# A selective scan whose unit becomes 4 states x 32 channels: replicas of delta and u kept over four sets of states, B replicated by PE once in four units

## The chip, the cores and the metric

The kernel runs on one core of one Trainium2 chip. Five engines work side by side, each through its own list of instructions in program order: PE (matmuls), DVE (vector operations, scans), ACT (activations), POOL (elementwise work, no access to PSUM) and SP (which here only issues DMAs). They wait for one another through semaphores. The metric is the time of one execution on the device in microseconds; lower is better.

## The reference

For each of 8 sequences of 1024 steps and 128 channels the input is normalised over the channels. Two selective scans with 16 states per channel run over the result, one forwards and one backwards, each with its own weights; their sum is multiplied by silu of a three-layer network with weights of +1 and -1, and added to the input. The scan is h[l] = exp(delta[l] A) h[l-1] + delta[l] B[l] x[l], the network 256 to 512 to 512 to 128 with relu between, all in fp32.

```python
def _selective_scan(x, x_proj_w, dt_proj_w, dt_proj_b, A_log, Dp):
    A = -jnp.exp(A_log)
    dbc = jnp.einsum('bld,nd->bln', x, x_proj_w)
    delta, Bm, Cm = jnp.split(dbc, [DT_RANK, DT_RANK + D_STATE], axis=-1)
    delta = jax.nn.softplus(jnp.einsum('blr,dr->bld', delta, dt_proj_w) + dt_proj_b)
    deltaA = jnp.exp(delta[..., None] * A)
    BX = delta[..., None] * Bm[:, :, None, :] * x[..., None]
    _, hs = jax.lax.associative_scan(comb, (deltaA, BX), axis=1)
    y = jnp.einsum('blds,bls->bld', hs, Cm)
    return y + Dp * x
...
y = _selective_scan(x, x_proj_w, dt_proj_w, dt_proj_b, A_log, D)
xb = x[:, ::-1]
yb = _selective_scan(xb, x_proj_b_w, dt_proj_b_w, dt_proj_b_b, A_b_log, D_b)
return y + yb[:, ::-1]
...
xn = _layernorm(x, axis=-1)
s = _L0_attn_ref(xn, L0_attn_x_proj_w, L0_attn_dt_proj_w, L0_attn_dt_proj_b, L0_attn_A_log, L0_attn_D, L0_attn_x_proj_b_w, L0_attn_dt_proj_b_w, L0_attn_dt_proj_b_b, L0_attn_A_b_log, L0_attn_D_b)
g = _silu(_L0_ffn_ref(xn, L0_ffn_k0, L0_ffn_k1, L0_ffn_k2, L0_ffn_s0, L0_ffn_s1, L0_ffn_s2))
x = x + s * g
```

## The kernel before

**Units.** The 2048 pairs of channel and state of one direction are cut into 16 units of 128 partitions: 8 channels x 16 states each. A batch (one sequence) has 32 units, 0 to 15 forwards and 16 to 31 backwards; the whole run has 256. A unit goes through these steps, each over all 1024 steps of time:

- SP, `spread_delta` (L347): the unit's 8 rows of delta are read from DRAM 16 times over into `d_rep`, a ring of four buffers. delta was written to DRAM as `delta_rows` by `store_delta`.
- ACT, `decay_half` (L514): exp(delta x A) of one half (512 steps) into one of two PSUM banks. A bank is free again when the scan of that half in the unit before has ended.
- PE, `replicate_u` (L866): u = delta x xn, in a high and a low part of float32r (`high_u` on ACT, `low_u` on DVE, brought together in `u_stack` by SP's `stack_u`), is spread over the 128 partitions by a matmul with a 0/1 matrix into `u_rep`, one PSUM tile of 1024 columns.
- DVE, `input_term` (L749): h = u_rep x B_rep. For every fourth unit (3, 7, ...) POOL does this instead (L454), three units ahead, from `u_sb`, a replica that SP loads from DRAM (`spread_u`).
- DVE, `scan` (L771): two scans of 512 steps over h in place, with the decay from PSUM. h is a ring of 8 buffers.
- POOL, `times_C` (L464): ch = h x C_rep.
- PE, `sum_states` (L876): every four units the states are summed into y with a 0/1 matrix.

`B_rep` and `C_rep` are made once for a direction, by a matmul of xn with weights whose columns are repeated, and copied from PSUM by ACT.

**Order.** All engines go through the same unit numbers, here called unit s; the loop over batches starts at unit 9 of one batch and ends at unit 8 of the next (written 32 to 40), so a turn works on the end of one batch and the beginning of the next. On DVE a unit s holds the input term of s, the second half scan of s - 1 and the first of s; ACT makes the decays for these in the same order; POOL has `times_C` of s - 1 and then, if due, the input term of s + 3. Everything else hangs on the unit numbers: the table `body` says at which unit PE makes each step of the network (`net0`, `net1`, `net2`), of the transposes (`turn`, `store`) and of the projections (`delta`, `B`, `C`), in two PSUM banks `work` used in turn, and ACT or DVE clears the bank at the step's last unit. A step waits until the step before the last has had its bank cleared (`bank_free`). The table `AT` places the rest: the statistics of the layer norm on DVE, `inverse` on POOL, `normalise` on ACT, the softplus of delta (`exp`, `small`, `log`, `log1p`, `softplus`), `u` (DVE's `delta_times_x`), the silu with its change of ACT's tables, and `gate_y`. Names with _0 are for the forward and with _1 for the backward direction.

**PE's list at unit s:** first `replicate_u` of s (if DVE makes its input term), then every fourth unit `sum_states`, then the steps of `body` for that unit.

Of the kernel before, what the change touches and what calls it, by code (L numbers as in the profile page):

```python
# [5 lines left out]
F32 = mybir.dt.float32  # L6
# [6 lines left out]
P = 128  # L13
# [13 lines left out]
def build_scan_and_gate(nc, x, x_proj, dt_proj, dt_bias, A_log, D_skip, k0, k1, k2, scales, out):  # L27
# [4 lines left out]
    CH = P // S  # L32
    GROUPS = D // CH
# [5 lines left out]
    QUADS = 4  # L39
    Q = P // QUADS  # L40
    PER_Q = GROUPS // QUADS
    NH = 8
    NCG = 8
    ND = 4
    AHEAD = 2
    NU = 2
    U_AHEAD = 5
    SHARE = 4
# [4 lines left out]
    assert NB > 2 and UNITS % NCG == 0 and UNITS % NH == 0 and QUADS == SHARE  # L53

    def group(k):

        return PER_Q * (k % QUADS) + k // QUADS

# [8 lines left out]
    def by_gpsimd(b, s):  # L67
# [10 lines left out]
        (0, (9, 9, 9, 10), "net1", 2, 0), (0, (10, 10, 10, 10), "net1", 3, 0), (0, (11, 11, 12, 12), "net2", 0, 0),  # L78
        (0, (13, 14), "net0", 1, 1), (0, (14, 15), "net0", 0, 1), (0, (15, 16), "net0", 2, 1), (0, (16, 17), "net0", 3, 1),
        (1, (17,), "turn", 0, 0), (1, (17,), "turn", 0, 1), (1, (18,), "delta", 0, 0), (1, (18,), "delta", 0, 1),  # L80
# [4 lines left out]
        (1, (31, U), "net0", 2, 0), (1, (U + 1, U + 2), "net0", 3, 0), (1, (U + 2,), "delta", 1, 0),  # L85
        (1, (U + 2,), "delta", 1, 1), (1, (U + 3, U + 3, U + 3, U + 4), "net1", 0, 0), (1, (U + 4,), "B", 1, 0),
        (1, (U + 5,), "B", 1, 1), (1, (U + 5, U + 5, U + 5, U + 5), "net1", 1, 0), (0, (U + 6,), "store", 0, 0),
        (0, (U + 6,), "store", 0, 1), (1, (U + 8,), "C", 1, 0), (1, (U + 8,), "C", 1, 1)]
# [14 lines left out]
    with ExitStack() as ctx:  # L103
# [16 lines left out]
        w_B = sb("w_B", [D, 2, P])  # L120
        w_C = sb("w_C", [D, 2, P])
# [30 lines left out]
        delta = sb("delta", [D, L])  # L152
        delta_rows = nc.dram_tensor("delta_rows", [2, D, L], F32).ap()
        d_rep = sb("d_rep", [P, ND, L])
        pos = sb("pos", [D, L])
        u_rows = nc.dram_tensor("u_rows", [2, P // QUADS, L], F32).ap()
        u_sb = sb("u_sb", [P, NU, L])
        u_hi = sb("u_hi", [D, L], F32R)
        u_lo = sb("u_lo", [D, L], F32R)

        stack = [sb(f"u_stack{d}", [P, 2, L], F32R) for d in range(2)]
        B_rep = [sb(f"B_rep{d}", [P, L]) for d in range(2)]
        C_rep = [sb(f"C_rep{d}", [P, L]) for d in range(2)]
# [8 lines left out]
        a_nat = first[0:GROUPS, 5 * D:7 * D].rearrange("g (d p) -> g d p", d=2)  # L172
        second = h[:, NH - 2, :]
        a_sc = second[0:GROUPS, 0:2 * P].rearrange("g (d p) -> g d p", d=2)
# [7 lines left out]
        u_rep = ctx.enter_context(nc.psum_tensor("u_rep", [P, L], F32))  # L182
# [10 lines left out]
        spread_zero = sem("spread_zero")  # L193
        spread_built = sem("spread_built")
        a_ordered = sem("a_ordered")
        gather_zero = sem("gather_zero")
        gather_summed = sem("gather_summed")
        gather_ready = sem("gather_ready")
        const_ready = sem("const_ready")
# [20 lines left out]
        u_hi_ready = sem("u_hi_ready")  # L220
        u_lo_ready = sem("u_lo_ready")
        u_stacked = sem("u_stacked")
        u_stored = sem("u_stored")
        u_sb_loaded = [sem(f"u_sb_loaded{n}") for n in range(NU)]
        delta_stored = sem("delta_stored")
        d_rep_loaded = [sem(f"d_rep_loaded{n}") for n in range(ND)]
        B_ready = sem("B_ready")
        C_ready = sem("C_ready")
# [7 lines left out]
        u_rep_ready = sem("u_rep_ready")  # L236
# [16 lines left out]
        def taken(i, ahead, units, step, arg, half):  # L253

            b = i + ahead
            if step == "net0":
                return h1_lo_ready, FM * (HALVES * b + half) + ORDER[half].index(arg) + 1
            if step == "net1":
                return h2_ready, FM * (HALVES * b + half) + arg + 1
            if step in ("delta", "B", "C"):  # L260
                return {"delta": z_taken, "B": B_ready, "C": C_ready}[step], HALVES * (2 * b + arg) + half + 1
            return {"turn": xnT_ready, "net2": net_out, "store": out_ready}[step], HALVES * b + half + 1
# [36 lines left out]
        def _(sp):  # L299
# [8 lines left out]
            def stack_u(b, d):  # L308

                for place, part, ready in ((0, u_hi, u_hi_ready), (P // 2, u_lo, u_lo_ready)):  # L310
                    after(sp, ready, 2 * b + d + 1)
                    for t in range(2):
                        sp.dma_start(stack[d][place:place + P // 2, t, :].bitcast(F32),
                                     part[t * P // 2:(t + 1) * P // 2, :].bitcast(F32)).then_inc(u_stacked, 16)

            def store_u(b, d):

                after(sp, u_ready, 2 * b + d + 1)
                sp.dma_start(u_rows[d], pos[P - P // QUADS:P, :]).then_inc(u_stored, 16)
# [13 lines left out]

# [37 lines left out]
            def units(i, now=True, following=True, more=True):  # L371
                for s in range(LEAD, UNITS + LEAD):
# [8 lines left out]
                    if s == AT["u_1"] + 2 and now:  # L381
                        store_u(i, 1)
# [609 lines left out]
```

## Time and profile before

| | |
|---|---|
| median of 3 runs | 1071.55 us (1071.01 to 1072.96) |
| profiled execution, its own time | 1070.91 us |
| its span, first to last instruction | 1069.1 us |
| DVE busy | 963.1 us (90%) |
| POOL busy | 856.5 us (80%) |
| PE busy | 747.4 us (70%) |
| ACT busy | 672.7 us (63%) |
| moved by DMA | 208.40 MB, mean 195 GB/s |

An engine's busy time is what its instructions take, without the issuing of DMAs. A span of 1069.1 us over 256 units is 4.2 us for a unit. The view by lines groups the instructions and says for each group how long the engine stood idle just before one and who ended that; the timeline gives the single instructions in order, with the same in brackets.

### The profile page before, as it was taken

What the parts mean: (1) busy time and instruction counts of PE and PEld (TensorE: products, weight loads), DVE (VectorE), ACT (ScalarE), POOL (GpSimd) and SP (SyncE); (2) the same over time, 40 slices, a digit from 0 to 9 for tenths busy, and PEclk for the clock granted to TensorE, in tenths of its full rate; (3) what the DMA queues carried; (4) which work ended last, traced back from release to release, by engine and by line L of the source; (5) the groups of instructions that cost most, each with busy time, mean ns of one, the idle gap of its engine ahead of it and who ended that gap; (6) DMA issues with size and microseconds to landing.
All of it is one profiled execution on the core that took longest, in us unless ns stands there. A gap on an engine that the chain in (4) does not pass through costs nothing.

```text
span 1069.1 us, 11668 instructions
## 1 busy us (share of the span) xinstructions
PE 747.4 (70%) x2602; PEld 349.7 (33%) x2602; DVE 963.1 (90%) x942; ACT 672.7 (63%) x1045; POOL 856.5 (80%) x400
## 2 busy tenths in 40 slices
PE   4676776767776776767767776777766857767573
PEld 2342333323332342332423333242332324333241
DVE  5598998989899898998989989898998989989995
ACT  4566758466674666658566585755848567585553
POOL 2297897779887798868978779786897869988895
PEclk9687888968888688988978798798988978889886
DMA  2979868788887878778797887978879787688991
GB/s 61 214 187 227 215 174 205 199 208 200 199 204 195 210 183 215 182 204 217 175 240 174 214 213 190 217 181 208 217 178 212 201 204 196 168 209 215 227 218 41
DMA packets 82225, 208.40 MB, mean 195 GB/s; under 512 B 9088, under 2 KB 34592, under 8 KB 82208
## 3 DMA queue, kind: packets, MB, share of 16 engines
q1 hardware_dynamic: 82208, 208.22, 80.2%
q8 instruction: 5, 0.08, 0.0%
q14 instruction: 12, 0.10, 0.0%
HBM read 176.74 MB, written 14.68 MB: 179 GB/s over the span
## 4 chain that ended last, share of the span: by engine, by line
issue 54%; POOL 37%; DVE 4%; PE 2%; POOLq 1%; ACT 1%; SPq 0%; DMA 0%; DVEq 0%
POOL ch L464 26%; POOL h L454 7%; POOL small L441 3%; DVE h L771 2%; DVE h L749 1%; POOLq L24 1%; PE work L908 1%; PE work L912 0%; POOL delta L446 0%; PE y L876 0%; PE work L916 0%; ACT h_hi L550 0%; POOLq L103 0%; DVE x_in L678 0%; PE u_rep L866 0%
## 5 line engine op out<-in xcount | busy, mean ns | idle before, releaser
L464 POOL TENSOR_TENSOR ch<-h,C_rep 128x1024 f32<-128x1024 f32 x256 | 620.0, 2432 | 157.0 <-DVE h L771 156.3
L771 DVE TENSOR_TENSOR_SCAN h<-decay,h 128x512 f32<-128x512 f32 x512 | 611.9, 1237 | 71.1 <-ACT decay L514 68.7
L514 ACT ACTIVATE decay<-d_rep,neg_A 128x512 f32<-128x512 f32 x512 | 348.9, 689 | 290.3 <-DVE h L771 287.4
L866 PE MATMUL u_rep<-u_stack,spread 128*128 128x512 f32 x384 | 171.6, 534 | 184.3 <-DVE h L749 182.0
L749 DVE TENSOR_TENSOR h<-u_rep,B_rep 128x1024 f32<-128x1024 f32 x192 | 230.9, 1203 | 10.7 <-PE u_rep L866 10.7
L454 POOL TENSOR_TENSOR h<-u_sb,B_rep 128x1024 f32<-128x1024 f32 x64 | 159.0, 2485 | 30.7 <-DMA u_sb<-u_rows 30.7
L866 PEld LDWEIGHTS u_rep<-u_stack,spread 128*128 128x128 f32 x384 | 73.3, 228 | 323.7 <-DVE h L749 288.0
L876 PE MATMUL y<-ch,gather 128*32 128x512 f32 x1024 | 130.4, 629 | 11.1 <-POOL ch L464 11.1
L922 PE MATMUL work<-h_hi,w 128*128 128x512 f32 x256 | 116.0, 453 | 1.2 <-ACT B_rep L535 1.2
L922 PE MATMUL work<-h_lo,w 128*128 128x512 f32 x256 | 111.1, 434 | 0.0
L912 PE MATMUL work<-xnT,w 128*128 128x512 f32 x128 | 94.7, 833 | 1.7 <-ACT C_rep L538 1.7
L916 PE MATMUL work<-h_hi,minus_sign 128*128 128x512 f32 x64 | 37.7, 589 | 66.5 <-ACT h_hi L550 66.3
L929 PE MATMUL work<-h,w 128*128 128x512 f32 x128 | 72.7, 697 | 0.0
L922 PEld LDWEIGHTS work<-h_hi,w 128*128 128x128 f32 x256 | 54.4, 212 | 26.0 <-issue 11.8
L876 PEld LDWEIGHTS y<-ch,gather 128*32 128x32 f32 x1024 | 27.7, 114 | 97.5 <-issue 79.6
L922 PEld LDWEIGHTS work<-h_lo,w 128*128 128x128 f32 x256 | 54.3, 212 | 14.7 <-issue 1.9
L908 PE MATMUL work<-xnT,w_C 128*128 128x512 f32 x64 | 40.0, 759 | 23.8 <-DVE x_res L781 22.3
L908 PE MATMUL work<-xnT,w_delta 128*128 128x512 f32 x64 | 43.8, 800 | 11.0 <-ACT h_lo L540 9.6
L542 ACT ACTIVATE h<-work,s_net 128x512 f32<-128x512 f32 x64 | 41.9, 678 | 14.5 <-PE work L922 13.8
L550 ACT ACTIVATE h_hi<-work,s_net 128x512 fp32r<-128x512 f32 x64 | 43.5, 680 | 9.9 <-PE work L912 9.9
L916 PEld LDWEIGHTS work<-h_hi,minus_sign 128*128 128x128 f32 x64 | 15.3, 238 | 98.5 <-ACT h_hi L550 90.8
L540 ACT ACTIVATE h_lo<-work,sign 128x512 fp32r<-128x512 f32 x64 | 42.8, 669 | 3.3 <-PE work L916 3.3
(91 smaller groups left out, 675.8 us busy)
## 6 DMA issues: line engine op xcount, KB each, us to landing
d_rep<-delta_rows SPq DMA_DIRECT2D x256, 512.0 KB, 5.5
u_sb<-u_rows SPq DMA_DIRECT2D x64, 512.0 KB, 6.4
delta_rows<-delta SPq DMA_DIRECT2D x16, 512.0 KB, 5.8
u_stack<-u_hi SPq DMA_DIRECT2D x32, 256.0 KB, 5.8
u_stack<-u_lo SPq DMA_DIRECT2D x32, 256.0 KB, 4.7
x_in<-in_x SPq DMA_DIRECT2D x8, 512.0 KB, 5.6
x_res<-in_x SPq DMA_DIRECT2D x8, 512.0 KB, 5.6
out<-x_res SPq DMA_DIRECT2D x16, 256.0 KB, 2.5
```

The lines of the kernel that those rows point to most:

```text
L454: pool.tensor_tensor(h[:, s % NH, :], u_sb[:, s // SHARE % NU, :], B_rep[s // GROUPS][:], ALU.mult)\
L464: pool.tensor_tensor(ch[:, s % NCG, :], h[:, s % NH, :], C_rep[s // GROUPS][:], ALU.mult)\
L514: act.activation(decay[:, k, :], d_rep[:, s % ND, steps(s, k)[1]], ACT.Exp, scale=neg_A[:, s // GROUPS, g:g + 1])\
L749: dve.tensor_tensor(h[:, s % NH, :], u_rep[:], B_rep[s // GROUPS][:], ALU.mult).then_inc(bx_ready, 1)
L771: dve.tensor_tensor_scan(into, a, into, initial, ALU.mult, ALU.add).then_inc(scanned[k], 1)
L866: last = pe.matmul(u_rep[:, cols(half)], sel, stack[d][:, t, cols(half)], start=True, stop=True)
L876: last = pe.matmul(y[q * Q:(q + 1) * Q, cols(half)], gather[:, (s % GROUPS) // QUADS, :], ch[:, (s - QUADS + 1 + q) % NCG, cols(half)], st ...
L908: last = pe.matmul(dst[:], w[:, arg, :], xnT[:, cols(half)], start=True, stop=True)
L912: pe.matmul(dst[:], w0[:, arg * P:(arg + 1) * P], xnT[:, cols(half)], start=True, stop=True)\
L916: last = pe.matmul(dst[:], minus_sign[:], h1_hi[:, arg, :], start=False, stop=True, skip_group_check=True)
L922: last = pe.matmul(dst[:], w1[:, t, arg * P:(arg + 1) * P], part[:, t, :], start=(t == 0 and part is h1_hi), stop=(t == FM - 1 and part is ...
L929: last = pe.matmul(dst[:], w2[:, t, :], h2[:, t, :], start=(t == 0), stop=(t == FM - 1))
```

## The change

- A unit becomes 32 channels (a block) x 4 states (a set): unit s has set s // 4 and block s % 4 within its direction. Replicas of delta and u depend on the block alone, so one load of four blocks serves a whole direction. SP's `load_delta` and `load_u` fetch a block as four DMAs, one for each state of the four, each of 32 rows into every fourth partition. The four blocks for the next direction are fetched at units 13 to 16 and 29 to 32, each when the last unit of this direction that reads it has been through.
- u has no high and low parts any more: all of u goes to DRAM (`store_u`) and comes back as `u_rep` in SBUF.
- B and C depend on the set: PE makes them once for a direction in 32 rows (step `BC`), ACT copies them into `bc`, SP stores them (`store_bc`). For DVE, PE replicates B of a set with a 0/1 matrix in fp32 (`select`) into PSUM `B_rep`, one tile that holds for the set's four units (`replicate_B`). For POOL, which makes the input term of the set's last unit, and for `times_C`, SP loads replicas `B_sb` and `C_rep` from DRAM, one pair for a set (`load_set`).
- `gather` becomes one matrix for all units. The tables `body` and `AT` are laid out anew; `normalise` has two halves.

The diff, cut to its core:

```diff
-    CH = P // S
-    GROUPS = D // CH
+    SL = 4
+    CH = P // SL
+    SETS = S // SL
+    BLOCKS = D // CH
+    GROUPS = SETS * BLOCKS
...
+    BX_AHEAD = 3
+    SET_AHEAD = 3
+    RELOAD = GROUPS - BLOCKS + 1
...
-        (1, (17,), "turn", 0, 0), (1, (17,), "turn", 0, 1), (1, (18,), "delta", 0, 0), (1, (18,), "delta", 0, 1),
...
+        (1, (17,), "turn", 0, 0), (1, (18,), "turn", 0, 1), (1, (18,), "delta", 0, 0), (1, (19,), "delta", 0, 1),
+        (0, (20, 20, 20, 20), "net1", 0, 1), (0, (21, 21, 21, 21), "net1", 1, 1), (0, (22, 22, 22, 22), "net1", 2, 1),
+        (0, (24, 24, 24, 24), "net1", 3, 1), (1, (24,), "BC", 0, 0), (1, (25,), "BC", 0, 1),
+        (0, (25, 25, 25, 25), "net2", 0, 1),
+        (1, (28, 29), "net0", 0, 0), (1, (29, 30), "net0", 1, 0), (1, (30, 31), "net0", 2, 0), (1, (31, U), "net0", 3, 0),
+        (1, (U + 1,), "delta", 1, 0), (1, (U + 2,), "delta", 1, 1), (1, (U + 5,), "BC", 1, 0), (1, (U + 5,), "BC", 1, 1),
+        (0, (U + 6,), "store", 0, 0), (0, (U + 6,), "store", 0, 1),
+        (1, (U + 6, U + 6, U + 6, U + 6), "net1", 0, 0), (1, (U + 8, U + 8, U + 8, U + 8), "net1", 1, 0)]
...
-        u_1=9, statistics=9, high_u_1=10, low_u_1=11, aggregate=11, rough_rstd=12,
-        inverse=13, normalise=14, exp_0=19, small_0=20, log_0=22,
-        log1p_0=23, softplus_0=23, u_0=26, high_u_0=28, low_u_0=28, silu=30,
-        exp_1=U + 3, small_1=U + 3, log_1=U + 5, log1p_1=U + 6,
-        softplus_1=U + 6, skip_term=U + 6, gate_y=U + 3)
+        u_1=9, statistics=9, aggregate=10, rough_rstd=11, inverse=12, normalise=(15, 16),
+        exp_0=20, log_0=21, small_0=21, log1p_0=23, softplus_0=24, u_0=26, silu=26,
+        exp_1=U + 4, log_1=U + 5, small_1=U + 5, log1p_1=U + 6, softplus_1=U + 7, skip_term=U + 6, gate_y=U + 3,
+        store_bc_0=26, store_bc_1=U + 6)
...
+            def load_block(rep, rows, d, g, loaded):
+                for r in range(SL):
+                    sp.dma_start(rep[r:P:SL, g, :], rows[d, g * CH:(g + 1) * CH, :]).then_inc(loaded[g], 16)
+            def load_delta(b, d, g):
...
+                    after(sp, a_ready[HALVES - 1], UNITS * b + GROUPS * d + GROUPS - BLOCKS + g + 1)
+                load_block(d_rep, delta_rows, 1 - d, g, d_rep_loaded)
+            def load_u(b, d, g):
+                s = GROUPS * d + GROUPS - BLOCKS + max(g, 1)
...
+                    after(sp, bx_ready, by_vector(b, s) + 1)
+                load_block(u_rep, u_rows, 1 - d, g, u_rep_loaded)
+            def load_set(b, m):
...
+                for rep, slot, row, loaded in ((B_sb, t % RING, 0, B_sb_loaded), (C_rep, t, S, C_rep_loaded)):
+                    rows = bc_rows[d, row + t * SL:row + (t + 1) * SL, :]
+                    sp.dma_start(rep[:, slot, :], rows.unsqueeze(0).to_broadcast([CH, SL, L]))\
...
+                        g = s - GROUPS * d - RELOAD
+                        if 0 <= g < BLOCKS:
+                            load_delta(i, d, g)
+                        if g == 1:
+                            load_u(i, d, 0)
+                        if 1 <= g < BLOCKS:
+                            load_u(i, d, g)
+                    m = s + SET_AHEAD
+                    if m % BLOCKS == 0 and ((now and m < UNITS) or (following and m >= UNITS)):
+                        load_set(*((i, m) if m < UNITS else (i + 1, m - UNITS)))
...
-                dve.tensor_tensor(h[:, s % NH, :], u_rep[:], B_rep[s // GROUPS][:], ALU.mult).then_inc(bx_ready, 1)
...
+                if t == 0:
+                    after(dve, u_rep_loaded[g], 16 * SL * (2 * b + d + 1))
+                if g == 0:
+                    after(dve, B_ready, UNITS // BLOCKS * b + s // BLOCKS + 1)
+                if s % GROUPS == GROUPS - BLOCKS + 1 and followed:
+                    after(dve, u_stored, 16 * (2 * b + d + 2))
+                after(dve, ch_ready, UNITS * b + s - NH + 1)
+                dve.tensor_tensor(h[:, s % NH, :], u_rep[:, g, :], B_rep[:], ALU.mult).then_inc(bx_ready, 1)
...
+            def replicate_B(b, s):
...
                 after(pe, bx_ready, by_vector(b, s))
                 for half in range(HALVES):
-                    last = pe.matmul(u_rep[:, cols(half)], sel, stack[d][:, t, cols(half)],
+                    last = pe.matmul(B_rep[:, cols(half)], select[rows, t, :], bc[rows, cols(half)],
                                      start=True, stop=True)
...
+                    m = s + 1
+                    if m % BLOCKS == 0 and ((now and m < UNITS) or (following and m >= UNITS)):
+                        replicate_B(*((i, m) if m < UNITS else (i + 1, m - UNITS)))
```

## Rows read from the trace of the kernel before

**Rows 1.** The page: span; busy us, share and instructions of each engine.

```profile
span 1069.1 us, 11668 instructions
...
PE 747.4 (70%) x2602; PEld 349.7 (33%) x2602; DVE 963.1 (90%) x942; ACT 672.7 (63%) x1045; POOL 856.5 (80%) x400
```

**Rows 2.** View by lines: shapes, count | busy us, mean ns | idle before, releaser.

```profile
L771 DVE TENSOR_TENSOR_SCAN h<-decay,h 128x512 f32<-128x512 f32 x512 | 611.9, 1237 | 71.1 <-ACT decay L514 68.7
L514 ACT ACTIVATE decay<-d_rep,neg_A 128x512 f32<-128x512 f32 x512 | 348.9, 689 | 290.3 <-DVE h L771 287.4 <-DMA d_rep<-delta_rows 1.1
L749 DVE TENSOR_TENSOR h<-u_rep,B_rep 128x1024 f32<-128x1024 f32 x192 | 230.9, 1203 | 10.7 <-PE u_rep L866 10.7
...
L735 DVE TENSOR_TENSOR pos<-delta,xnT 128x1024 f32<-128x1024 f32 x16 | 35.3, 2204 | 0.0
L740 DVE TENSOR_TENSOR u_lo<-pos,u_hi 128x1024 fp32r<-128x1024 f32 x16 | 34.6, 2162 | 1.1 <-ACT u_hi L593 1.1
```

**Rows 3.** Timeline of DVE, one unit: start, us, engine, line, operation, count.

```profile
509.38 1.20 DVE L749 TENSOR_TENSOR h<-u_rep,B_rep 128x1024 f32<-128x1024 f32 x1
510.49 2.39 DVE L771 TENSOR_TENSOR_SCAN h<-decay,h 128x512 f32<-128x512 f32 x2
512.80 1.20 DVE L749 TENSOR_TENSOR h<-u_rep,B_rep 128x1024 f32<-128x1024 f32 x1
```

**Rows 4.** Timeline of DVE, 550 to 620 us: scans that waited, idle in brackets.

```profile
551.87 2.40 DVE L771 TENSOR_TENSOR_SCAN h<-decay,h 128x512 f32<-128x512 f32 x2 [2.99 <-ACT decay L514]
...
566.19 2.40 DVE L771 TENSOR_TENSOR_SCAN h<-decay,h 128x512 f32<-128x512 f32 x2 [1.66 <-ACT decay L514]
...
619.61 2.40 DVE L771 TENSOR_TENSOR_SCAN h<-decay,h 128x512 f32<-128x512 f32 x2 [4.23 <-ACT decay L514]
```

**Rows 5.** View of waits: us in total, times, longest us.

```profile
DVE h L771 <- ACT decay L514: 68.7, 30, 4.4
```

**Rows 6.** Timeline of ACT, 615 to 631 us: normalise, a turn's copy, delta's evacuation.

```profile
615.81 3.19 ACT L571 ACTIVATE x_in<-x_in,shift,rstd 128x128 f32<-128x128 f32 x8 [1.94 <-POOL shift L436]
...
626.65 0.58 ACT L523 COPY xnT<-work 128x512 f32<-128x512 f32 x1
...
629.51 0.67 ACT L530 ACTIVATE ez<-work,bias_dt 128x512 f32<-128x512 f32 x1
630.08 0.68 ACT L531 ACTIVATE pos<-work,bias_dt 128x512 f32<-128x512 f32 x1
```

**Rows 7.** Timeline of SP's DMA issues: a replica of 512 KB, a store of 128 KB.

```profile
593.98 0.52 SPq L347 DMA_DIRECT2D d_rep<-delta_rows  x1
596.77 0.35 SPq L319 DMA_DIRECT2D u_rows<-pos  x1
```

**Rows 8.** View of line 347 (the 256 replicas of delta), issue to landing.

```profile
DMA to landing us min/median/max: 4.2/5.5/12.2
```

**Rows 9.** Windows: length, busy us of PE, PEld, DVE, ACT, POOL, PEclk, DMA, GB/s.

```profile
3.00:3.50 0.50, 0.00 (x0) 0.00 (x0) 0.00 (x0) 0.00 (x0) 0.50 (x1) 1.00 1.16 351
588.00:590.50 2.50, 2.50 (x7) 1.93 (x6) 2.50 (x3) 1.38 (x2) 1.93 (x1) 0.50 0.99 228
...
642.00:644.00 2.00, 2.00 (x18) 0.74 (x11) 2.00 (x3) 1.47 (x2) 2.00 (x2) 1.00 1.02 229
663.00:664.00 1.00, 0.00 (x0) 0.00 (x0) 1.00 (x2) 0.00 (x0) 1.00 (x1) 1.00 1.00 406
```

**Rows 10.** Timeline of POOL: three `times_C` on end.

```profile
629.04 7.20 POOL L464 TENSOR_TENSOR ch<-h,C_rep 128x1024 f32<-128x1024 f32 x3
```

**Rows 11.** Timeline of PE, 574 to 589 us: skip term, C behind the store, net1.

```profile
574.89 1.88 PE L885 MATMUL y<-xnT,skip_diag 128*128 128x512 f32 x4
...
583.33 2.83 PE L908 MATMUL work<-xnT,w_C 128*128 128x512 f32 x4 [3.18 <-DVE x_res L781]
...
588.37 0.63 PE L922 MATMUL work<-h_hi,w 128*128 128x512 f32 x1
588.80 0.63 PE L922 MATMUL work<-h_lo,w 128*128 128x512 f32 x1
```

More of the change, by code:

```diff
@@ L152, in build_scan_and_gate @@
         delta = sb("delta", [D, L])
+        pos = sb("pos", [D, L])
+        bc = sb("bc", [P, L])
         delta_rows = nc.dram_tensor("delta_rows", [2, D, L], F32).ap()
[L154 to L163, printed above, removed]
+        u_rows = nc.dram_tensor("u_rows", [2, D, L], F32).ap()
+        bc_rows = nc.dram_tensor("bc_rows", [2, 2 * S, L], F32).ap()
+        d_rep = sb("d_rep", [P, BLOCKS, L])
+        u_rep = sb("u_rep", [P, BLOCKS, L])
+        B_sb = sb("B_sb", [P, RING, L])
+        C_rep = sb("C_rep", [P, SETS, L])
         h = sb("h", [P, NH, L])
@@ L532, in evacuate @@
                         .then_inc(z_taken, 1)
-                elif step == "B":
-                    act.copy(B_rep[arg][:, cols(half)], src[:]).then_inc(B_ready, 1)
-                elif step == "C":
-                    act.copy(C_rep[arg][:, cols(half)], src[:]).then_inc(C_ready, 1)
+                elif step == "BC":
+                    rows = slice(2 * S * arg, 2 * S * (arg + 1))
+                    after(act, bc_stored, 16 * (2 * b + arg - 1))
+                    after(act, B_ready, UNITS // BLOCKS * (b - 1) + SETS * (arg + 1))
+                    act.copy(bc[rows, cols(half)], src[rows, :]).then_inc(bc_ready, 1)
                 elif step == "net0":
@@ L565, in rough_rstd, with normalise @@
                 act.activation(rough[:], rough[:], ACT.Exp, scale=-0.5).then_inc(rough_ready, 1)
-            def normalise(b):
+            def normalise(b, half):
                 after(act, newton_step, 5 * (b + 1))
-                for j in range(TILES):
+                for j in range(half * TH, (half + 1) * TH):
                     last = act.activation(x_in[:, j, :], x_in[:, j, :], ACT.Identity, scale=rstd[:, j:j + 1],
@@ L614, in units @@
                             act.wait_ge(small_loaded, 16 * 7)
-                    if s == AT["normalise"] and following and now:
-                        normalise(i + 1)
+                    for half in range(HALVES):
+                        if s == AT["normalise"][half] and following and now:
+                            normalise(i + 1, half)
                     if s == AT["exp_0"] and following:
@@ L628, in units @@
                         log_of(i + 1, 1)
-                    if s == AT["high_u_1"] and now:
-                        high_u(2 * i + 1)
             units(-1, opening, LEAD, UNITS + LEAD, now=False)
@@ L644, in _ @@
             for d in range(2):
-                last = dve.tensor_copy(a_sc[:, d, :].rearrange("g (s c) -> g s c", c=CH),
-                                       a_nat[:, d, :].rearrange("g (c s) -> g s c", s=S))
+                for t in range(SETS):
+                    last = dve.tensor_copy(a_sc[:, d, t, :].rearrange("g (c s) -> g c s", s=SL),
+                                           a_nat[:, d, :].rearrange("g (c s) -> g c s", s=S)[:, :, t * SL:(t + 1) * SL])
             last.then_inc(a_ordered, 1)
@@ L817, in units @@
                         delta_times_x(i, 1)
-                    if s == AT["low_u_1"] and now:
-                        low_u(2 * i + 1)
                     if s == AT["gate_y"] and now:
@@ L843, in _ @@
             for d in range(2):
-                last = pe.transpose(work[1][:, 2 * D + d * GROUPS:2 * D + (d + 1) * GROUPS],
-                                    a_sc[:, d, :], ident[0:GROUPS, 0:GROUPS])
+                for t in range(SETS):
+                    at = 2 * D + d * GROUPS + t * BLOCKS
+                    last = pe.transpose(work[1][:, at:at + BLOCKS], a_sc[:, d, t, :], ident[0:BLOCKS, 0:BLOCKS])
             last.then_inc(work_full[1], 1)
@@ L874, in sum_states @@
                 for half in range(HALVES):
-                    for q in range(QUADS):
-                        last = pe.matmul(y[q * Q:(q + 1) * Q, cols(half)], gather[:, (s % GROUPS) // QUADS, :],
-                                         ch[:, (s - QUADS + 1 + q) % NCG, cols(half)], start=False,
+                    for g in range(BLOCKS):
+                        last = pe.matmul(y[g * CH:(g + 1) * CH, cols(half)], gather[:],
+                                         ch[:, (s - BLOCKS + 1 + g) % NCG, cols(half)], start=False,
                                          stop=(s == UNITS - 1), skip_group_check=True)
```

268 lines of the change are left out of this document (106 added, 162 removed), and 4 rows, old and new, of the table body.

## The prediction

> **What bounds the kernel now.** The page first [rows 1]: DVE is busy for 963.1 of 1069.1 us. The groups by line [rows 2] say what it does: 512 scans, 192 input terms and some long extras; its idle time before scans is 71.1 us, nearly all put down to ACT's decay. So DVE sets the time, with ACT late now and then. See next how regular DVE is [rows 3]: a unit in which it makes the input term takes 3.42 us (509.38 to 512.80: input term, second half of the scan of the unit before, first half of this one's scan); a unit whose input term POOL makes has the two half scans only, 2.31 (510.49 to 512.80). Then where DVE stands [rows 4]: the waits for ACT of one batch are 2.99, 1.66 and, in the next, 4.23 us, and so on in every batch. The view of waits sums them to 68.7 us in 30 waits [rows 5]. The longest stands behind ACT's normalise, which itself waits 1.94 and takes 3.19 [rows 6]; the 2.99 stands behind the silu.
>
> **What goes.** u's high and low parts leave DVE 16 `u_lo` of 2.16 us, 34.6 [rows 2]: plain gain on the bounding engine. The 68.7 of waits goes too, and new ones are entered below. The silu moves to unit 26, where DVE has `delta_times_x` (2.20 [rows 2]) behind the scans and ACT no longer has two net0 activations beside it: its 2.99 is covered in every batch but the last, where `delta_times_x` is not made (2 us stay). Normalise is cut in two. Together 103.3. The matmuls for `u_rep` leave PE; I count that at nothing, as PE's one wait in DVE's input terms was 10.7 at the start [rows 2], where the new path of u to DRAM and back is about as long. With no new wait the time would be 1070.9 - 103.3, 968.
>
> **What comes: the transfers in one heap.** Before, each unit fetched its own 512 KB replica of delta shortly ahead. Now four blocks of delta and four of u are fetched at each change of direction, each as four DMAs of 128 KB, and each only when the last reader of the old block is done. I follow one change, T = 0 at DVE's start of unit 13 (or 29). Unit 12's second decay ends at T = -0.35: the scan before it frees its bank at 2.26 of the unit's 3.42 us, and ACT takes 0.69 [rows 2] and some 0.1 ahead of it. SP then issues delta 0, B and C of the next set (512 KB each), delta 1, u 0, u 1, delta 2, u 2, delta 3, u 3. An issue costs 0.35 for 128 KB and 0.52 for 512 KB [rows 7], so SP stays ahead of the queue. DVE needs u 0 when it starts unit 16: 3.42 + 3.42 + 2.31 = 9.15.
> The price of a block is the one thing that the trace doesn't show. Replicas (8 rows, each read 16 times) ran at 229 GB/s with a full queue: 2.3 us for 512 KB. The load of x, 1024 different rows, ran at 351 GB/s alone at the start: 1.5. A store ran at 406: 1.3 [rows 9]. A block reads 32 different rows, so it is nearest to the x load: I take 1.5, with 1.3 and 2.3 as ends. B and C are replicas of 4 rows: 2.3. The least time from issue to landing of 512 KB is 4.2 [rows 8], so 1.9 of it is not transfer.
> The Trainium skill (DMA: Bandwidth & Descriptors, section SWDGE vs HWDGE vs iDMA) gives a lone load stream from SP in rows of 4 KiB 408.7 GB/s, which makes a block 1.3 us; this trace's replicas, also in rows of 4 KB, ran at 229, and by that a block is 2.3.
> So u 0 lands at -0.35 + 1.9 + 1.5 + 2.3 + 2.3 + 1.5 + 1.5 = 10.65, and DVE waits 1.5. Its two half scans are queued behind that, and so ACT and POOL stand as well. The last block, u 3, lands at 1.55 + 4.6 + 8 x 1.5 = 18.15. POOL waits for this one: its input term of unit 19 stands ahead of `times_C` of unit 16. POOL works in steps of 2.35 (three on end in 7.20 [rows 10], each begun a little before its forerunner ends): that term to 20.5, four `times_C` to 29.9, the term of unit 23 to 32.25, one `times_C` to 34.6, then `small` to 36.95.
>
> **First change in a batch (unit 16).** While DVE waits for u 0, ACT works off normalise's halves, which by themselves would make scans 0.9 and 0.7 late (2.8 us of extras in each of units 15 and 16, where the cycle leaves 1.9 and 2.1); the larger sum counts, 1.6. In unit 18 the second turn and a delta evacuation meet: from 0.75 on the copy 0.57, PE's two-pass matmul at 1.0 to 1.9 (pairs of such, 1.88 to 2.83 [rows 11]), the two evacuations 0.57 apart, 1.26 [rows 6], and the decay, against 3.42: 1.7 late. DVE ends unit 23 at 10.75 + 10.26 + 1.7 + 2.31 + 10.26 + 2.31 = 37.6, after `small`, so log1p doesn't wait. Sum 3.3.
>
> **Second change (unit 32).** 1.5 for u 0. `small_1` moves from unit 35 to 37, one ahead of log1p; DVE comes to log1p at 10.65 + 10.26 + 2.31 + 1.2 + 10.26 = 34.6, `small` ends at 37.0: 2.4. With u in time POOL's order alone still gives 1.45. Then PE: net1 of the next batch stands at unit 38 behind the store, in the bank that `add_residual` frees, and `replicate_B` for unit 40 stands behind it. PE waits there now too, 3.18 for x_res, and comes back with the clock granted at 0.50, the lower level of 1.2 GHz [rows 9]: net1's matmuls come 0.43 apart there, and four two-pass matmuls take 2.83, against 1.88 in the skip term before [rows 11]. So from 0.6 before DVE's end of unit 38: 8 x 0.43 + 0.2 = 3.6, then 1.9 to 2.8 for B: ready 5.0 to 5.8 after that end, and DVE comes 2.3 after it. 2.7 to 3.5; I take 3.1. Sum 7.0.
>
> **Other new waits.** At the other sets PE has from unit 2's input term to the start of unit 4, 1.15 + 1.15 + 2.31 = 4.6, and needs 1.9 to 2.8: covered, unless something stands ahead of it on PE; without that cover some 1 us for each of 64 sets. DVE's term of unit 29 waits for u's store, issued at the end of unit 26: 2.31 + 3.42 = 5.7 for it, against 4.2 for a landing [rows 8]: nothing. ACT's wait for delta 0 has units to spare, as it heads the heap.
>
> **The sum.** A turn of the batch loop loses 3.3 + 7.0 = 10.3; 7 turns 72.1. The last batch adds its change of direction, 1.5, and the silu's 2. So 103.3 - 75.6 = 27.7 better. The profiled execution took 1070.9 us for a span of 1069.1: 1070.9 - 27.7 = 1043. The median before, 1071.55, lies 0.6 above that execution, less than the sum resolves.
>
> **The rivals.**
> (a) Slower: a block costs what a replica costs, 2.3. u 0 lands at 13.05 (wait 3.9), u 3 at 24.55, `small` ends at 43.3. First change: 3.9 + 1.7 + 0.7 (POOL's term of unit 19) + 2.7 (log1p) = 9.0. Second: 3.9 + 2.4 + 3.9 + 3.1 = 13.3. 7 x 22.3 and 5.9 for the last batch are 162 lost against 103 gained: 1130. It decides from a block of about 1.8 us on. For it: every load in 4 KB pieces in the trace has that rate. Against: all of those read rows that 16 partitions share.
> (b) Faster still: a block at 1.3. u 0 at 10.05, u 3 at 16.55; 3.3 and 0.9 + 1.45 + 3.1 lost, 64 in all: 1032. It is the stream's rate of the page above. With the heap and PE at no cost at all, 1.7 and 1.45 stay: 992.
> (c) The input term becomes slow: its first operand is now in SBUF, the second in PSUM, in the rows here the other way round. A DVE operation with both in SBUF takes 2.20 beside POOL, against 1.20 [rows 2]: 192 x 1.0, about 1235. Against: one operand still is in PSUM.
> (d) B's replica late at every set, as PE's queue holds net steps that wait for ACT: 64 x 1 more, about 1105.
>
> **How the numbers follow.** Forecast (blocks from 1.4 to 1.8 us; 1036 to 1071) 0.44, (a) 0.28, (b) with the floor 0.19, (c) 0.03, (d) 0.06. The range goes from 1012, below (b), to 1112, most of the way to (a). A measurement of this kernel can tell some 0.2%, 2 us. Faster: (b) and most of the forecast, 0.58; same 0.05; slower 0.37.
>
> **What would show it.** Right: no `u_lo`; input terms of 1.20; a DVE wait of 1 to 2 us for `u_rep` at each change of direction, POOL's longest waits there too; one DVE wait of about 3 us a batch for PE's B_rep and one for `small`; some 300 GB/s in the heap (230 for (a)). Wrong: DVE waits of 4 us for `u_rep`, or none; waits for B_rep at every set; input terms of 2 us; decays that wait for `d_rep`.

## The result and the profile after

The changed kernel takes 1219.78 us (median, 1215.76 to 1223.0) against 1071.95 for the kernel before on the same chip: 1.137 times as long, interval 1.135 to 1.140. The forecast was 1043 with 1112 as the upper end.

The page of after (span, then busy us and share of each engine) stands beside [rows 1]:

```profile
span 1218.3 us, 10947 instructions
...
PE 848.6 (70%) x2416; PEld 319.6 (26%) x2416; DVE 929.8 (76%) x926; ACT 636.8 (52%) x996; POOL 847.0 (70%) x399
```

DVE's work fell by 33.3 us (963.1 to 929.8), as forecast. Its idle time rose from 106.0 to 288.5. So on DVE the whole loss is waiting. PE got 101 us busier, although the matmuls of `u_rep` (171.6 us before, first line) are gone:

```profile
L866 PE MATMUL u_rep<-u_stack,spread 128*128 128x512 f32 x384 | 171.6, 534 | 184.3 <-DVE h L749 182.0 <-DMA u_stack<-u_lo 2.2
L876 PE MATMUL y<-ch,gather 128*32 128x512 f32 x1024 | 130.4, 629 | 11.1 <-POOL ch L464 11.1
```

The view by lines of after says where DVE and PE stand (columns as in [rows 2]):

```profile
L754 DVE TENSOR_TENSOR_SCAN h<-decay,h 128x512 f32<-128x512 f32 x512 | 613.8, 1239 | 179.5 <-ACT decay L514 165.6 <-POOL h L453 10.2
L732 DVE TENSOR_TENSOR h<-u_rep,B_rep 128x1024 f32<-128x1024 f32 x192 | 230.4, 1200 | 55.7 <-DMA u_rep<-u_rows 42.3 <-PE B_rep L843 13.4
L714 DVE SCALAR_TENSOR_TENSOR delta<-delta,small 128x1024 f32<-128x1024 f32 x16 | 41.8, 2610 | 17.4 <-POOL small L439 17.3
...
L759 DVE TENSOR_TENSOR gate<-y,gate 128x1024 f32<-128x1024 f32 x8 | 9.8, 1225 | 18.3 <-PE y L853 18.3
...
L843 PE MATMUL B_rep<-bc,select 32*128 32x512 f32 x256 | 207.1, 950 | 121.4 <-DVE h L732 120.5
L853 PE MATMUL y<-ch,gather 128*32 128x512 f32 x1024 | 204.1, 940 | 17.5 <-POOL ch L464 17.5
```

The scans wait 165.6 us for ACT's decay, where it was 68.7 [rows 2, 5]. The replicas of B cost PE 207.1 us, and the sum over states, the same 1024 matmuls as before (second line above), went from 629 to 940 ns each.

The view of waits (us in total, times, longest) then tells why ACT is late:

```profile
ACT h L541 <- PE work L901: 137.6, 23, 12.9
...
POOL h L453 <- DMA u_rep<-u_rows: 123.2, 16, 42.6
...
ACT h_lo L539 <- PE work L895: 70.2, 19, 5.1
PE work L901 <- DVE x_res L764: 68.9, 7, 10.2
ACT gate L544 <- PE work L908: 62.4, 16, 6.5
ACT ez L529 <- PE work L884: 61.4, 16, 6.7
```

ACT waits 331.6 us (137.6 + 70.2 + 62.4 + 61.4) for steps of PE: net1, net0, net2 and the projection of delta. Its decays are queued behind these. In the trace of before the same four waits are 34.8:

```profile
ACT h L542 <- PE work L922: 13.8, 10, 1.7
...
ACT gate L545 <- PE work L929: 9.1, 8, 1.7
...
ACT ez L530 <- PE work L908: 8.6, 9, 2.2
...
ACT h_lo L540 <- PE work L916: 3.3, 4, 0.9
```

Laid over PE's timeline, the 331.6 us divide so: in about 89 of them PE does the sum, in 60 it stands idle for x_res ahead of net1, in 18 it makes B's replica, and in 143 it does steps of the network or of delta themselves; the rest is gaps. PE's idle time for DVE ahead of B's replica, 120.5 us in the view by lines, falls on less than 1 us of them. The timeline shows one place with the sum, all engines:

```profile
567.01 3.78 PE L843 MATMUL B_rep<-bc,select 32*128 32x512 f32 x4
...
570.72 3.64 PE L853 MATMUL y<-ch,gather 128*32 128x512 f32 x16
...
574.29 2.08 PE L884 MATMUL work<-xnT,w_delta 128*128 128x512 f32 x2
...
576.41 0.69 ACT L529 ACTIVATE ez<-work,bias_dt 128x512 f32<-128x512 f32 x1 [6.69 <-PE work L884]
...
578.29 2.40 DVE L754 TENSOR_TENSOR_SCAN h<-decay,h 128x512 f32<-128x512 f32 x2 [5.64 <-ACT decay L514]
```

PE had delta's second half to do for ACT, and did B's replica of the next set and the sum of the last four units first: 7.28 us from 567.01 to 574.29. ACT stood for 6.69, its next decay behind it, and DVE for 5.64. The window over this stretch (length, busy PE, PEld, DVE, ACT, POOL, granted clock, DMA share, GB/s) has TensorE at the lower level, 1.2 GHz:

```profile
567.00:574.00 7.00, 7.00 (x21) 1.76 (x20) 3.65 (x4) 2.46 (x4) 7.00 (x4) 0.50 0.99 320
```

The second kind of place is net1 of unit 38, for which PE waits until the residual is added:

```profile
658.47 0.79 PE L901 MATMUL work<-h_hi,w 128*128 128x512 f32 x1 [9.63 <-DVE x_res L764]
...
662.05 1.98 PE L843 MATMUL B_rep<-bc,select 32*128 32x512 f32 x4
662.16 0.69 ACT L541 ACTIVATE h<-work,s_net 128x512 f32<-128x512 f32 x1 [11.94 <-PE work L901]
...
663.46 1.28 DVE L754 TENSOR_TENSOR_SCAN h<-decay,h 128x512 f32<-128x512 f32 x1 [4.53 <-ACT decay L514]
```

And SP's issues of the heap at a change of direction:

```profile
612.17 2.38 SPq L312 DMA_DIRECT2D d_rep<-delta_rows  x4
...
631.27 2.44 SPq L312 DMA_DIRECT2D u_rep<-u_rows  x4
```

Four DMAs of 128 KB take SP 2.4 us to issue, 0.60 each. From 612.17 to the end of the last issue, 633.71, the 32 issues of blocks and the two of B and C fill SP almost without a gap. The window over most of it (columns as above) shows that the DMA engines were not full, at a share of 0.77:

```profile
618.00:632.00 14.00, 10.15 (x28) 2.53 (x26) 9.90 (x10) 7.32 (x12) 7.43 (x4) 0.74 0.77 244
```

### The profile page after: what moved, and what is told of

Read it like the earlier page. It is cut to its first block, busy times and chain, and to the rows that moved or that the text cites. A ratio compares the mean times of both kernels' runs of the same rounds, so it can differ in the third digit from the quotient of the medians.

```text
span 1218.3 us, 10947 instructions
## 1 busy us (share of the span) xinstructions
PE 848.6 (70%) x2416; PEld 319.6 (26%) x2416; DVE 929.8 (76%) x926; ACT 636.8 (52%) x996; POOL 847.0 (70%) x399
## 4 chain that ended last, share of the span: by engine, by line
PE 31%; issue 20%; POOL 15%; ACT 11%; DVE 10%; SPq 8%; DMA 2%; DVEq 1%; POOLq 1%; ACTq 0%
POOL ch L464 12%; PE y L853 9%; PE B_rep L843 9%; SPq L312 7%; DVE h L754 6%; ACT decay L514 6%; PE work L908 4%; PE work L901 4%; DVE h L732 2%; PE work L884 2%; POOL h L453 2%; DMA u_rep<-u_rows 2%; POOL small L439 2%; ACT x_in L570 1%; DVE stats L644 1%
## 5 line engine op out<-in xcount | busy, mean ns | idle before, releaser
L754 DVE TENSOR_TENSOR_SCAN h<-decay,h 128x512 f32<-128x512 f32 x512 | 613.8, 1239 | 179.5 <-ACT decay L514 165.6
L843 PE MATMUL B_rep<-bc,select 32*128 32x512 f32 x256 | 207.1, 950 | 121.4 <-DVE h L732 120.5
L732 DVE TENSOR_TENSOR h<-u_rep,B_rep 128x1024 f32<-128x1024 f32 x192 | 230.4, 1200 | 55.7 <-DMA u_rep<-u_rows 42.3
L453 POOL TENSOR_TENSOR h<-u_rep,B_sb 128x1024 f32<-128x1024 f32 x64 | 150.8, 2357 | 123.2 <-DMA u_rep<-u_rows 123.2
L853 PE MATMUL y<-ch,gather 128*32 128x512 f32 x1024 | 204.1, 940 | 17.5 <-POOL ch L464 17.5
L901 PE MATMUL work<-h_hi,w 128*128 128x512 f32 x256 | 121.2, 473 | 76.4 <-DVE x_res L764 68.9
L843 PEld LDWEIGHTS B_rep<-bc,select 32*128 32x128 f32 x256 | 63.7, 275 | 230.6 <-DVE h L732 159.1
L541 ACT ACTIVATE h<-work,s_net 128x512 f32<-128x512 f32 x64 | 43.5, 679 | 137.7 <-PE work L901 137.6
L891 PE MATMUL work<-xnT,w 128*128 128x512 f32 x128 | 83.5, 741 | 3.2 <-ACT bc L537 3.2
L853 PEld LDWEIGHTS y<-ch,gather 128*32 128x32 f32 x1024 | 35.8, 148 | 175.8 <-issue 124.8
L539 ACT ACTIVATE h_lo<-work,sign 128x512 fp32r<-128x512 f32 x64 | 43.3, 676 | 70.2 <-PE work L895 70.2
L908 PE MATMUL work<-h,w 128*128 128x512 f32 x128 | 65.1, 655 | 0.9 <-ACT h L541 0.9
L714 DVE SCALAR_TENSOR_TENSOR delta<-delta,small 128x1024 f32<-128x1024 f32 x16 | 41.8, 2610 | 17.4 <-POOL small L439 17.3
L529 ACT ACTIVATE ez<-work,bias_dt 128x512 f32<-128x512 f32 x32 | 21.7, 678 | 61.4 <-PE work L884 61.4
```

Source lines behind the costliest of these rows:

```text
L453: pool.tensor_tensor(h[:, s % NH, :], u_rep[:, g, :], B_sb[:, slot, :], ALU.mult)\
L732: dve.tensor_tensor(h[:, s % NH, :], u_rep[:, g, :], B_rep[:], ALU.mult).then_inc(bx_ready, 1)
L754: dve.tensor_tensor_scan(into, a, into, initial, ALU.mult, ALU.add).then_inc(scanned[k], 1)
L843: last = pe.matmul(B_rep[:, cols(half)], select[rows, t, :], bc[rows, cols(half)], start=True, stop=True)
L853: last = pe.matmul(y[g * CH:(g + 1) * CH, cols(half)], gather[:], ch[:, (s - BLOCKS + 1 + g) % NCG, cols(half)], start=False, stop=(s == U ...
L891: pe.matmul(dst[:], w0[:, arg * P:(arg + 1) * P], xnT[:, cols(half)], start=True, stop=True)\
```

## Experiments

Three theories stood against each other. Q: PE's queue is in order, and B's replica and the sum stand in it ahead of steps that ACT awaits before its next decay. H: the heap of transfers, with SP's issues, comes late. L: PE simply has too much to do. Each run names the waits that it should move. The diffs are cut to their core; `(...)` stands for conditions that stay, and changed semaphore counts are left out. The time of after is 1219.8 us throughout; each run stands beside its own runs of before (medians 1071.4 to 1073.2).

**The sum later.** The sum of four units moves behind the background steps of the next unit; nothing is taken out.

```diff
-                    if s % BLOCKS == 3 and (...): sum_states(... s - 4 ...)
                     for b, step, arg, half, bank, p, t in sec.parts(s, i): ... background(...)
+                    if s % BLOCKS == 0 and (...): sum_states(... s - 5 ...)
-   gate_y=U + 3
+   gate_y=U + 4
```

> One thing moved: PE's sum over the states (16 matmuls, 3.64 us at the low clock) goes from the front of units 15, 19, 31, ... behind PE's other steps of units 16, 20, 32, ...; gate_y follows by one unit. Theory Q (PE's queue: B's replica and the sum stand ahead of steps whose result ACT awaits ahead of its next decay): the 5.64 us wait behind delta's second half (unit 19) falls by about 3.5, the 1.66 behind net0 (unit 31) goes, and up to 1.9 at unit 16; 6 to 7 us a turn of the batch loop, 7 turns, so about 1170 to 1178. Theory H (the heap of transfers at the change of direction is the loss): no change, 1215 to 1222. Theory L (PE has too much to do in all, its order is indifferent): no change.

Measured: 1170.24 us, ratio 1.091 (1.086 to 1.097), 49.5 less. Waits and, from the timeline, delta's half and the sum:

```profile
DVE h L754 <- ACT decay L514: 66.8, 37, 4.7
DVE h L732 <- DMA u_rep<-u_rows: 54.3, 19, 13.3
```
```profile
546.92 2.08 PE L884 MATMUL work<-xnT,w_delta 128*128 128x512 f32 x2
...
550.99 2.39 DVE L754 TENSOR_TENSOR_SCAN h<-decay,h 128x512 f32<-128x512 f32 x2
551.28 1.93 PE L853 MATMUL y<-ch,gather 128*32 128x512 f32 x16
```

With PE doing the same matmuls, the waits for decays fall by 98.8 us, and the scan behind delta no longer waits. That is Q, and against L. The waits for the gate fall too, from 18.3 to 6.2. About half of this comes back elsewhere: DVE's waits for `small` rise from 17.3 to 34.3, those of scans for POOL's input term from 10.2 to 34.0, and DVE's own busy time from 929.8 to 949.6. The waits for `u_rep` don't rise: 13.3 of the 54.3 is the first wait of the program, which the trace of after puts down to B's replica (13.4), and the 41.0 left are level with after's 42.3.

**B replicated once.** B's replica is made for the first of the four sets of a direction only, and the other three sets use it.

```diff
-                    if m % BLOCKS == 0 and (...): replicate_B
+                    if m % GROUPS == 0 and (...): replicate_B
```

> Leaves work out: PE replicates B for the first of four sets of a direction only, and DVE's input terms of the other three sets use that replica; 48 of 64 replicas (3.2 us each on PE, 155 us) are gone. Q: ACT's waits for PE fall by about half, DVE's waits for decays from 165.6 to about 80, time about 1130. H: about 1215. If the coupling of PE to DVE through the one B tile is the matter (PE waits 120 us for DVE before B), about the same as Q, but with PE's waits ahead of other steps unchanged in number.

Measured: 1143.8 us, ratio 1.067 (1.061 to 1.073), 76.0 less. B's matmuls fall from 207.1 to 60.4 us, so about half of the work removed (146.7) shows in the time. ACT's four waits for PE fall from 331.6 to 214.6, less than the half that Q expected, and the time stays above Q's 1130. The run takes PE's waits for DVE ahead of B away too, so by itself it doesn't tell the length of B from the coupling through the one B tile; that the coupling isn't the matter is seen above, where these waits fall on less than 1 us of ACT's.

```profile
DVE h L754 <- ACT decay L514: 97.4, 51, 4.7
```

**One DMA for a block.** A block of 512 KB comes as one DMA with each row read four times, in place of four of 128 KB.

```diff
-                for r in range(SL):
-                    sp.dma_start(rep[r:P:SL, g, :], rows[d, g * CH:(g + 1) * CH, :])
+                sp.dma_start(rep[:, g, :], rows[d, g * CH:(g + 1) * CH, :].unsqueeze(1).to_broadcast([CH, SL, L]))
```

> Each block of delta and u comes by one DMA of 512 KB (each row read four times by one issue) in place of four of 128 KB. Bytes are the same; issues at a change of direction fall from 32 to 8. H with SP's issue as the limit (0.6 us each, 2.4 us a block): u lands some 6 us earlier, DVE's waits for u_rep fall from 42.3 to under 10 us and those for small (17.3) and POOL's input term (10.2) to under 10, so about 1160. H with the transfer as the limit: no change in the waits. Q: DVE's 42 go, but part comes back as waits for decays at units 16 to 20, which the wait for u hides now: 1185 to 1205.

Measured: 1209.22 us, ratio 1.128 (1.121 to 1.134): 10.6 less, short of what H by issues (about 1160) and Q (1185 to 1205) expected; nor did the waits stay, as H by transfers had it.

```profile
DVE h L754 <- ACT decay L514: 185.8, 81, 4.9
DVE h L732 <- DMA u_rep<-u_rows: 23.8, 14, 3.3
```
```profile
POOL h L453 <- DMA u_rep<-u_rows: 71.5, 16, 37.0
```

The transfers did come sooner: DVE waits 18.5 us less for `u_rep`, POOL 51.7 less. But the waits for decays rose by 20.2. What the heap gave was taken by waits behind ACT, which the next runs trace to PE's queue.

**The store earlier.** The two store steps stand at unit 37, so that net1 of unit 38 finds its buffer free.

```diff
-        (0, (U + 6,), "store", 0, 0), (0, (U + 6,), "store", 0, 1),
+        (0, (U + 5,), "store", 0, 0), (0, (U + 5,), "store", 0, 1),
```

> The kernel after, with both store steps of a block (the PE step that opens the residual and output of a batch) queued one unit earlier, at unit 37 instead of 38, so that net1 of unit 38 finds PE's buffers free sooner. Theory Q (PE's queue decides, because ACT waits in order for PE's steps before it starts its next decay): the DVE wait of 4.53 us per turn at net1 of unit 38 goes, 7 turns, about 30 us, so 1185 to 1195 us, and the waits of PE work L901 for DVE's x_res fall from 68.9 us. Theory H (the transfers and SP's issue decide): no change, 1214 to 1223, because no transfer is touched. Theory L (the sum of PE's work decides): no change either, as PE does the same work.

Measured: 1169.94 us, ratio 1.090 (1.086 to 1.094): 49.9 less, where 30 had been expected. PE's wait of 68.9 us for x_res is gone from the list, and the decays' 165.6 are 120.2:

```profile
DVE h L754 <- ACT decay L514: 120.2, 69, 5.6
```

ACT's waits for net1 went from 137.6 to 61.2. The 4.53 of the expectation was only the first DVE wait behind that place; DVE's waits for `small` fell too, from 17.3 to 8.4. The decays' 45.4 and the 8.9 of `small` make 54.3, so the gain lies in DVE's waits; which decays hold the part beyond 7 x 4.53 wasn't followed.

**Three edits: both moves and one DMA for a block.**

> The kernel after with three edits together: the sum over states behind the background steps of the next unit, one 512 KB DMA per replica block, and the store steps one unit earlier. If the three are separate (alone 49.6 and 10.6 us measured, 30 expected), 1220 - 90 = 1130 us. Theory Q expects more than the sum, since the gain of the single DMA was given back in waits for ACT's decays (165.6 to 185.8 us) and these are now shortened: 1085 to 1125 us. Theory H, with the transfers as the bound: not below 1120 us, and the DVE's waits for u_rep stay at 40 to 55 us. Theory L, with PE's total of some 850 us at the same clock: not below 1150 us.

Measured: 1058.4 us, ratio 0.986 (0.980 to 0.991). That is 161.4 below after, where the three alone gave 49.5, 49.9 and 10.6, 110.0 together, and 1.4% below the kernel before. It is below all that was expected: Q's 1085 to 1125, and the floors that H (1120) and L (1150) set. Waits, and SP's issue of two blocks:

```profile
DVE h L754 <- ACT decay L514: 51.5, 37, 2.1
DVE h L732 <- DMA u_rep<-u_rows: 27.6, 14, 3.2
```
```profile
549.88 0.51 SPq L311 DMA_DIRECT2D d_rep<-delta_rows  x1
550.50 0.54 SPq L311 DMA_DIRECT2D u_rep<-u_rows  x1
```

A block takes 0.51 to 0.59 us to issue (medians over the run for delta and u), against 2.4. The next run tells which edit holds the surplus of 51.4.

**The two moves alone.** The sum later and the store earlier, the four DMAs kept.

> The kernel after with the two moves in PE's queue alone (the sum behind the background steps of the next unit, the store steps one unit earlier) and the replica blocks still as four DMAs. Alone the two gave 49.6 and 49.9 us, and with the single DMA 161.4 us. If the moves are separate, 1220 - 99 = 1121 us, and the single DMA would be worth 62 us on top, against 10.6 us alone: then the transfers had been hidden behind PE's queue (theory Q with the transfers as second in line). If the two moves help each other (a decay that is late from one step is late for the next too), 1070 to 1085 us, and the single DMA stays at 10 to 25 us. Theory L: not below 1115 us.

Measured: 1138.85 us, ratio 1.061 (1.057 to 1.065), 80.9 less, nearest to the 1121 of separate moves: the two overlap by 18.5 of their 99.4. The decays' waits are down to 40.2, and the transfers lead:

```profile
DVE h L732 <- DMA u_rep<-u_rows: 41.3, 17, 3.7
DVE h L754 <- ACT decay L514: 40.2, 31, 2.4
DVE h L754 <- POOL h L453: 31.8, 16, 4.5
DVE delta L714 <- POOL small L439: 25.2, 12, 4.8
```
```profile
POOL h L453 <- DMA u_rep<-u_rows: 153.4, 16, 42.3
```

POOL stands for the last block of each heap, and with it what DVE awaits from POOL. The single DMA, worth 10.6 us by itself, is worth 80.5 on top of the moves (1138.85 - 1058.4). Not all of that is waiting: DVE's busy time is 957.1 us here and 930.4 with the single DMA, 26.7 less, most of it in log1p's sum and `delta_times_x`, whose inputs both lie in SBUF (97.9 us here, 73.4 there). Why these two take longer here wasn't separated. So H was right as the second in line: hidden behind PE's queue until that was mended.

**B in two float32r parts.** The three edits, and B's replica made as two float32r products: ACT rounds B, POOL subtracts.

```diff
-                    last = pe.matmul(B_rep[...], select[rows, t, :], bc[...], start=True, stop=True)
+                    pe.matmul(B_rep[...], select_r[rows, t, :], bc_hi[...], start=True, stop=False)
+                    last = pe.matmul(B_rep[...], select_r[rows, t, :], bc_lo[...], start=False, stop=True)
+                act.copy(bc_hi[rows, cols(half)], src[rows, :])
+                pool.tensor_tensor(bc_lo[rows, :], bc[rows, :], bc_hi[rows, :].bitcast(F32), ALU.subtract)
```

> As the run with three edits, and B is replicated by PE in two float32r parts (a rounded part by ACT, the rest by a subtraction on POOL) in place of float32 matmuls: per set four float32r matmuls of 512 columns at some 0.43 to 0.63 us each in place of 3.78 us. Theory Q: 1.3 to 2.1 us less per set in PE's queue, of which, by the run that replicated B once (181 us of PE's work less, 76 us of time), some 4 parts in 10 show: 35 to 55 us below the run with three edits, so 1040 to 1085 us, about level with the kernel before (1071). Theory H: no change to the run with three edits, within 5 us. Theory L: the whole 83 to 134 us.

Measured: 1026.8 us, ratio 0.956 (0.953 to 0.959), faster than both kernels, 31.6 below the run before it: a little short of the 35 to 55 of Q, far from L's 83. But the saving on PE was smaller than expected too: its busy time fell by 56.4 (794.5 to 738.1), of which 31.6 is again about half. Waits, one of the four matmuls of a set, and POOL's subtraction in the view by lines:

```profile
DVE h L780 <- ACT decay L539: 27.0, 23, 2.0
```
```profile
555.59 0.49 PE L869 MATMUL B_rep<-bc_hi,select_r 32*128 32x512 f32 x1
```
```profile
L469 POOL TENSOR_TENSOR bc_lo<-bc,bc_hi 32x1024 fp32r<-32x1024 f32 x16 | 38.9, 2432 | 18.7 <-ACT bc L563 16.4
```

**The same moves in the kernel before.** Its sums and its store are moved in the same way, and a net1 step goes from unit 37 to 38, behind the store; its units and its replicas stay.

> The kernel before (one state per unit is not what it has: its own units, u replicated by PE for each unit, high and low parts of u) with the same two moves in PE's queue: its sums over states go behind the background steps of the next unit, and both store steps one unit earlier, ahead of net1. It asks whether the moves would have helped any such kernel. Theory Q: the replicas of u stay spread over single units in before, so its queue has a sum but no block of B in front of ACT's steps, and of its 68.7 us of DVE waits for ACT's decays about half can go: 1030 to 1060 us. Rival N (the moves cure only what the change made): within 5 us of 1071.

Measured: 1087.39 us, ratio 1.013 (1.010 to 1.017), slower than before. Both expectations miss. The decays' waits stay (62.2 against 68.7 [rows 5]), and DVE now waits for PE's replica of u, 32.9 us against 10.7:

```profile
DVE h L771 <- ACT decay L514: 62.2, 31, 4.4
DVE h L749 <- PE u_rep L866: 32.9, 15, 10.2
```

So the moves cure what the change brought and are no gain in this kernel by themselves. Which of the three steps moved costs here wasn't separated.

## Why the prediction was wrong

**The sum, term by term.** The forecast entered 75.6 us of new waits; the trace of after, by the view of lines:

| term | forecast | after |
|---|---|---|
| scans behind ACT (normalise, unit 18, silu) | 7 x 3.3 + 2.0 = 25.1 | 165.6 |
| input terms behind `u_rep` | 7 x 1.5 + 1.5 = 12.0 | 42.3 |
| log1p behind `small` | 7 x 2.4 = 16.8 | 17.3 |
| input term of unit 40 behind B | 7 x 3.1 = 21.7 | 0 |
| gate behind the sum; scans behind POOL | 0 | 18.3 and 10.2 |

The 13.4 for B's first replica lies at the start, where before had 10.7 [rows 2]. Of the gate's 18.3, 5.9 is old: the trace of before has it too. The 3.3 of the first row has in it the wait for `u_rep` at the first change of direction, as the forecast let only the larger of that wait and normalise's count (1.6). The trace has both: 3.34 for `u_rep` at 554.49, then 1.70 and 0.41 for decays at 557.40 and 561.32.

**What failed.** The step is "Other new waits", with the sentence on `u_rep` ahead of it. It asked of B's replica only whether DVE gets it in time ("covered"), and there it was right: after the first, DVE never waits for it. It didn't ask who else stands behind it on PE. ACT does: in order, with its decays behind its evacuations. What the forecast put at nothing here came to 331.6 us of ACT's waits for PE, against 34.8 before, and through them to most of the first row's 165.6. The longer part of what stood ahead was the sum, 89 of these us, and not B's replica itself, 18. PE's work went from 192 short replicas of u, each with a pause, to a float32 replica and a sum back to back every four units, 3.24 and 3.19 us on the mean (207.1 and 204.1 over 64) and 7.3 together in the place shown, where a step for ACT was due. The run with the sum later shows this cause, as nothing but the order changed; the runs with B once and with B in two parts show it from the other side, by shorter work. Of the 178 us that the terms miss, 140.5 stand in the first row. Rival (d) named the queue, but with its harm on B's side and 1 us a set.

**PE's price.** Four float32 matmuls for a set were put at 1.9 to 2.8 [rows 11]. They took 3.24 on the mean: 3.78 at 567.01, where the granted clock was 0.50, the lower of the two levels, and 1.98 at 662.05, behind net1 and at a granted clock of 1.00. The sum of 16 matmuls took 3.64 after that 3.78, and 1.93 in the run with the sum later, behind net steps, at 1.00 as well. The 2.83 of [rows 11], which the forecast took for the lower level, came from a stretch with 0.68 on the mean, as a window of before shows (columns as above):

```profile
583.30:586.20 2.90, 2.83 (x4) 0.77 (x4) 2.90 (x4) 0.69 (x1) 2.86 (x2) 0.68 0.79 201
```

Over the span the granted clock was 0.728, against 0.844 before; the run with B in two parts has 0.784.

**net1 behind the store.** The place and the wait were right and the victim wrong: PE's 3.18 became 9.63, and it reached DVE through ACT (4.53) instead of through B's replica (3.1). The run with the store earlier gave 49.9 us for it, where the forecast had 21.7.

**The heap.** The block's transfer price wasn't the question. "SP stays ahead of the queue" rested on 0.35 us for an issue of 128 KB [rows 7], a store; a block's DMA, 32 rows into every fourth partition, took 0.60. Thirty-two of them make 19 us of SP's time. The last block, u 3, was there 23.7 us after the first issue began (612.17), when POOL's input term started:

```profile
635.83 2.34 POOL L453 TENSOR_TENSOR h<-u_rep,B_sb 128x1024 f32<-128x1024 f32 x1 [5.10 <-DMA u_rep<-u_rows]
```

Rival (a) has 24.9, the forecast 18.5. So it came nearly as late as in rival (a), by issue and not by transfer. The Trainium skill (Trainium Kernel Development and Optimization, Key Constraints) says that spreading DMAs over several issuing engines saves only the sequencer's issue time; the runs agree that such time can be the limit, as the single DMA shows, 0.51 to 0.59 for the same bytes. What a block costs in transfer is seen where SP was ahead of it. In the run with three edits the first two blocks of u, the third of delta and the third of u had all been issued by 545.4, and the window behind that (columns as above) has full DMA engines:

```profile
545.00:550.00 5.00, 4.22 (x6) 1.12 (x4) 3.42 (x4) 2.42 (x5) 3.37 (x2) 0.50 1.02 418
```

At 418 GB/s a block of 512 KB is 1.25 us, an estimate from that rate, so the forecast's 1.5 was a little too high and rival (a)'s 2.3 much too high for such blocks. The 408.7 GB/s that the prediction took from the Trainium skill (DMA: Bandwidth & Descriptors, SWDGE vs HWDGE vs iDMA) is near this. The window is of blocks whose rows one DMA reads four times; the heap of four DMAs a block never ran free of SP.

**What held.** DVE's work fell by 33.3 (34.6 forecast, `u_lo`). The input term with swapped operands takes 1.20, so rival (c) is out. `small` cost 17.3 (16.8), in part by luck: 4.8 of it stands in the first batch, where the forecast had none, and the turns have 1.5 to 2.4 each. B reaches DVE in time at every other set. And the floor, "with the heap and PE at no cost at all", 992, lies 35 us below the best run, 1026.8.

## What to carry to other kernels

When work on an engine off the critical path is made larger or lumpier, cost it by who is queued behind it, not by its own consumer alone: here an in-order queue on PE delayed ACT's evacuations, and with them decays that PE has no part in. Put long steps without a hurry (the sum) behind short ones that another engine awaits, then look again: a second limit may be hidden by the first, as the single DMA was, worth 10.6 us before the moves and 80.5 after. And take the price of an issue from a DMA of the same shape.

## What the runs showed of the hardware

- SP's issue time goes by the shape and number of DMAs, not by bytes: 0.35 us for a store of 128 KB [rows 7], 0.34 for a store of 512 KB (`u_rows` in after, median), 0.60 for 128 KB into every fourth partition, 0.51 to 0.59 for 512 KB with repeated rows.
- Loads of 32 rows, each read four times, ran at 418 GB/s with the DMA engines full (share 1.02); replicas of 8 rows, each read 16 times, at 229 with a share of 1.02 [rows 9].
- The same matmuls take about twice as long where the granted clock is 0.50 as where it is 1.00: the sum 3.64 us against 1.93, B's replica 3.78 against 1.98.
- POOL's subtraction on 32 partitions takes 2.43 us, as long as its product on 128 (2.42 in the same run).
